# A language-model tower on one core: 257-column embedding product, 128-column transform table, another order of steps in attention

### What does this kernel compute?

```python
freq_feat = jnp.concatenate([real_rot, imag_rot], axis=-1)
x = freq_feat @ fte_w + fte_b
x = x * jnp.cos(pp) + jnp.roll(x, 1, axis=-1) * jnp.sin(pp)
residual = x
x_ft = jnp.fft.rfft(xb, axis=2, norm='ortho')     # xb: x in 8 blocks of 32 channels
xm = x_ft[:, :, :nm, :]                           # nm = 32 modes
...                                               # mixing of modes, inverse transform, layernorms, GELU MLP
h = h + _L0_attn_ref(_layernorm(h, axis=-1), L0_attn_Wqkv, L0_attn_Wproj)   # causal, 16 heads of 16
h = h + _L0_ffn_ref(_layernorm(h, axis=-1), L0_ffn_w_gate, L0_ffn_w_up, L0_ffn_w_down)   # FP4 blocks, SiLU
```

### What does the change do?

The embedding matrix becomes 257 columns wide: the last channel stands once more in front, so that columns 0 to 255 are the rolled product and columns 1 to 256 the plain one. VectorE reads both as two overlapping views of the same bank, with the sines first and the cosines second. The transform table holds its 64 columns twice, and ScalarE takes the first 64 of each half. GpSimd gathers straight from the token table, without a copy of the indices, on eight semaphores and in an unrolled loop. In attention, TensorE's steps and ScalarE's copies are reordered.

```diff
-        dft = sb("dft", [P, MC])
+        dft = sb("dft", [P, P])
...
-        w_embed = sb("w_embed", [FEAT + 1, 2 * D])
-        phase_cs = sb("phase_cs", [P, 2 * D])
+        w_embed = sb("w_embed", [FEAT + 1, D + 1])
+        phase_sc = sb("phase_sc", [P, 2, D])
...
-        def gather(pool, i, slot):
-
-            s = slot % 2
-            after(pool, gathered[s], (i - s) * 8)
-            nc.gpsimd.tensor_copy(idx[s][:, :], tokens[:, bass.ds(i, 1)]).then_inc(idx_ready, 1)
-            pool.wait_ge(idx_ready, i + 1)
+        def gather(pool, i):
+            after(pool, gathered[i % GATHERS], (i // GATHERS) * 16)
             after(pool, feats_turned, i - RING + 1)
-            hold(pool, passed_pool)
-            nc.gpsimd.indirect_dma_start(out=feats[slot][:, :], out_offset=None, in_=a["table"],
-                                         in_offset=bass.IndirectOffsetOnAxis(ap=idx[s][:, :], axis=0)
-                                         ).then_inc(gathered[s], 16)
+            nc.gpsimd.indirect_dma_start(out=feats[i % RING][:, :], out_offset=None, in_=a["table"],
+                                         in_offset=bass.IndirectOffsetOnAxis(ap=tokens[:, i:i + 1], axis=0)
+                                         ).then_inc(gathered[i % GATHERS], 16)
...
-                step(v.tensor_copy(w_embed[:, D + 1:2 * D], w_embed[:, 0:D - 1]))
-                step(v.tensor_copy(w_embed[:, D:D + 1], w_embed[:, D - 1:D]))
+                step(v.tensor_copy(w_embed[:, 0:1], w_embed[:, D:D + 1]))
...
-                with pool.Fori(1, B // RING) as r:
-                    for slot in range(RING):
-
-                        gather(pool, r * RING + slot, slot)
+                for i in range(RING, B):
+                    gather(pool, i)
...
-                                   ps_dft[s][:, 0:HALVES * MC].rearrange("p (m b) -> p m b", b=1)).then_inc(spec_written, 1)
+                                   ps_dft[s][:, 0:HALVES * P].rearrange("p (h m) -> p h m", h=HALVES)[:, :, 0:MC]).then_inc(spec_written, 1)
...
-                    nc.tensor.matmul(ps_emb[s][:, :], feats_t[s][:, :], w_embed[:, :], start=True, stop=True).then_inc(embedded, 1)
+                    nc.tensor.matmul(ps_emb[s][:, 0:D + 1], feats_t[s][:, :], w_embed[:, :], start=True, stop=True).then_inc(embedded, 1)
...
-                        last = nc.tensor.matmul(ps_dft[s][:, h * MC:(h + 1) * MC], emb[s][:, h * P:(h + 1) * P], dft[:, :],
+                        last = nc.tensor.matmul(ps_dft[s][:, h * P:(h + 1) * P], emb[s][:, h * P:(h + 1) * P], dft[:, :],
...
-                    nc.vector.tensor_tensor(rotated[s][:, :], ps_emb[s][:, :], phase_cs[:, :], ALU.mult).then_inc(phase_applied, 1)
+                    rolled = ps_emb[s][:, 0:D]
+                    both = bass.AP(rolled.tensor, rolled.offset, [list(rolled.ap[0]), [1, 2], [1, D]])
+                    nc.vector.tensor_tensor(rotated[s][:, :, :], both, phase_sc[:, :, :], ALU.mult).then_inc(phase_applied, 1)
...
-            TURN = {"k": (3, 2), "o": (6, 1), "y": (7, 1), "q": (3, 2), "qm0": (4, 1), "v": (2, 1), "qm1": (4, 1), "x": (1, 1)}
+            TURN = {"k": (3, 2), "y": (7, 1), "o": (6, 1), "q": (3, 2), "qm0": (4, 1), "v": (2, 1), "qm1": (4, 1), "x": (1, 1)}
...
-                run_steps(act, B, [(3, take_k), (6, take_o), (7, take_y), (3, take_q), (4, take_qm(0)), (2, take_v), (4, take_qm(1)),
+                run_steps(act, B, [(3, take_k), (7, take_y), (6, take_o), (3, take_q), (4, take_qm(0)), (2, take_v), (4, take_qm(1)),
...
-                run_steps(pe, B, [(4, scores(0)), (4, scores(1)), (3, turn_k), (6, turn_o), (2, project_qk), (7, turn_y), (7, project_out),
-                                  (3, turn_q), (4, turn_qm(0)), (2, project_v), (5, values(range(0, 4))), (4, turn_qm(1)),
+                run_steps(pe, B, [(4, scores(0)), (4, scores(1)), (3, turn_k), (2, project_qk), (7, turn_y), (6, turn_o), (7, project_out),
+                                  (3, turn_q), (5, values(range(0, 4))), (4, turn_qm(0)), (2, project_v), (4, turn_qm(1)),
```

More of the change, by code:

```diff
@@ L160, in tower @@
         tokens = fb("tokens", [P, B], I32)
-        idx = [fb(f"idx{s}", [P, 1], I32) for s in range(2)]
-        tokens_loaded, idx_ready = sem("tokens_loaded"), sem("idx_ready")
-        gathered = [sem(f"gathered{s}") for s in range(2)]
+        tokens_loaded = sem("tokens_loaded")
+        GATHERS = 8
+        gathered = [sem(f"gathered{s}") for s in range(GATHERS)]
         feats_turned = sem("feats_turned")
-        def gather(pool, i, slot):
-            s = slot % 2
-            after(pool, gathered[s], (i - s) * 8)
-            nc.gpsimd.tensor_copy(idx[s][:, :], tokens[:, bass.ds(i, 1)]).then_inc(idx_ready, 1)
-            pool.wait_ge(idx_ready, i + 1)
+        def gather(pool, i):
+            after(pool, gathered[i % GATHERS], (i // GATHERS) * 16)
             after(pool, feats_turned, i - RING + 1)
-            hold(pool, passed_pool)
-            nc.gpsimd.indirect_dma_start(out=feats[slot][:, :], out_offset=None, in_=a["table"],
-                                         in_offset=bass.IndirectOffsetOnAxis(ap=idx[s][:, :], axis=0)
-                                         ).then_inc(gathered[s], 16)
+            nc.gpsimd.indirect_dma_start(out=feats[i % RING][:, :], out_offset=None, in_=a["table"],
+                                         in_offset=bass.IndirectOffsetOnAxis(ap=tokens[:, i:i + 1], axis=0)
+                                         ).then_inc(gathered[i % GATHERS], 16)
         with ExitStack() as ph:
@@ L243, in _ @@
                 sp.dma_start(pos[:, :], a["pos_phases"][0:T, :]).then_inc(loaded_embed, 16)
-                sp.dma_start(w_embed[FEAT:FEAT + 1, 0:D], a["fte_b"].rearrange("(o d) -> o d", o=1)).then_inc(loaded_tables, 16)
+                sp.dma_start(w_embed[FEAT:FEAT + 1, 1:D + 1], a["fte_b"].rearrange("(o d) -> o d", o=1)).then_inc(loaded_tables, 16)
                 sp.dma_start(ident[:, :], c["ident"]).then_inc(loaded_tables, 16)
@@ L293, in _ @@
                 act.wait_ge(setup_chain, 21)
-                nc.scalar.activation(phase_cs[:, D:2 * D], reduced[:, :], ACT.Sin)
-                nc.scalar.activation(phase_cs[:, 0:D], folded[:, :], ACT.Sin).then_inc(act_chain, 1)
+                nc.scalar.activation(phase_sc[:, 0, :], reduced[:, :], ACT.Sin)
+                nc.scalar.activation(phase_sc[:, 1, :], folded[:, :], ACT.Sin).then_inc(act_chain, 1)
                 act.wait_ge(loaded_mlp, 16 * MLP_LOADS)
@@ L312, in _ @@
                 for i in range(RING):
-                    gather(pool, i, i)
+                    gather(pool, i)
             def tile_jobs():
@@ L376, in _ @@
                 step(v.tensor_scalar(feat_re[:, :], feat_re[:, :], small[:, 14:15], None, ALU.mult))
-                step(v.scalar_tensor_tensor(out=w_embed[0:FEAT, 0:D], in0=feat_im[:, :], scalar=small[:, 15:16],
+                step(v.scalar_tensor_tensor(out=w_embed[0:FEAT, 1:D + 1], in0=feat_im[:, :], scalar=small[:, 15:16],
                                             in1=feat_re[:, :], op0=ALU.mult, op1=ALU.add))
                 dve.wait_ge(loaded_tables, 16 * TABLES)
-                step(v.tensor_copy(w_embed[:, D + 1:2 * D], w_embed[:, 0:D - 1]))
-                step(v.tensor_copy(w_embed[:, D:D + 1], w_embed[:, D - 1:D]))
+                step(v.tensor_copy(w_embed[:, 0:1], w_embed[:, D:D + 1]))
                 def quantise(x2, n):
@@ L439, in tower @@
             feats_t = [tb(f"feats_t{s}", [FEAT + 1, P]) for s in range(2)]
-            rotated = [tb(f"rotated{s}", [P, 2 * D]) for s in range(2)]
+            rotated = [tb(f"rotated{s}", [P, 2, D]) for s in range(2)]
             emb = [tb(f"emb{s}", [P, D]) for s in range(2)]
@@ L484, in write_spectrum @@
                     act.wait_ge(dft_done, i + 1)
-                    nc.scalar.copy(spectrum[:, :, :, bass.ds(i, 1)].rearrange("p h m b -> p (h m) b"),
-                                   ps_dft[s][:, 0:HALVES * MC].rearrange("p (m b) -> p m b", b=1)).then_inc(spec_written, 1)
+                    nc.scalar.copy(spectrum[:, :, :, bass.ds(i, 1)].rearrange("p h m b -> p h (m b)"),
+                                   ps_dft[s][:, 0:HALVES * P].rearrange("p (h m) -> p h m", h=HALVES)[:, :, 0:MC]).then_inc(spec_written, 1)
                 run_steps(act, B, [(0, evacuate_feats), (2, write_spectrum)], 2)
@@ L495, in turn_feats @@
                     s = n % 2
-                    pe.wait_ge(gathered[s], (i - s) * 8 + 16)
+                    pe.wait_ge(gathered[n % GATHERS], (i - n % GATHERS) * (16 // GATHERS) + 16)
                     after(pe, feats_t_ready, i - 1)
@@ L527, in rotate @@
                     after(dve, res_stored[s], (i - s) * 8)
-                    nc.vector.tensor_tensor(emb[s][:, :], rotated[s][:, 0:D], rotated[s][:, D:2 * D], ALU.add).then_inc(emb_ready, 1)
+                    nc.vector.tensor_tensor(emb[s][:, :], rotated[s][:, 1, :], rotated[s][:, 0, :], ALU.add).then_inc(emb_ready, 1)
```

(2 more changed lines are left out.)

### What does the profiler show before the change?

One profiled execution on the slowest core, in us unless ns is written; L12 is line 12 of the kernel. 1 busy time (PEld: TensorE's weight loads), 2 busy tenths in 40 slices (PEclk: granted clock), 3 DMA queues, 4 the chain that ended last, 5 costly groups with the idle time before them and its releaser, 6 DMA issues. The chain is left out here.

```text
span 4312.7 us, 83570 instructions
## 1 busy us (share of the span) xinstructions
PE 3953.4 (92%) x23492; PEld 2891.5 (67%) x23492; DVE 3276.3 (76%) x6686; ACT 1930.0 (45%) x3604; POOL 1667.2 (39%) x1983
## 2 busy tenths in 40 slices
PE   2999689999999699999999999999979999999999
PEld 1666578888888466666666666666656666666666
DVE  5444467777776577777777777777769999999998
ACT  1222044444444355555555555555544444444444
POOL 5441044444444433333333333333323434344433
PEclk8555799999999899999999999999999999999999
DMA  3221111111111100000000000000011111111111
GB/s 96 62 62 52 27 39 40 39 39 39 39 39 35 46 27 29 29 29 29 29 29 29 29 29 29 29 29 29 28 32 46 45 46 45 46 45 46 45 46 40
DMA packets 191793, 169.26 MB, mean 39 GB/s; under 512 B 36849, under 2 KB 188402, under 8 KB 191474
## 3 DMA queue, kind: packets, MB, share of 16 engines
q1 hardware_dynamic: 181426, 156.06, 11.8%
q10 hardware_dynamic: 6208, 8.20, 0.6%
q0 software_dynamic: 4096, 4.20, 0.5%
HBM read 99.05 MB, written 69.34 MB: 39 GB/s over the span
## 5 line engine op out<-in xcount | busy, mean ns | idle before, releaser
L1451 PE MATMUL ps_gu<-w_gu,ff_xqt 128*128 128x352 f32 x2048 | 641.3, 466 | 0.9 <-ACT ff_xqt L1410 0.9
L1451 PEld LDWEIGHTS ps_gu<-w_gu,ff_xqt 128*128 128x128 f32 x2048 | 380.4, 191 | 203.8 <-issue 3.0
L1020 POOL TENSOR_SCALAR_AFFINE_SELECT at_probs<-at_probs 128x2048 f32<-128x2048 f32 x128 | 256.6, 2005 | 623.2 <-ACT at_probs L1091 623.2
L1107 PE MATMUL ps_tr<-ident,at_stack 128*128 128x128 f32 x3072 | 433.7, 277 | 35.8 <-ACT at_qt L1035 32.2
L1107 PEld LDWEIGHTS ps_tr<-ident,at_stack 128*128 128x128 f32 x3072 | 343.2, 141 | 107.1 <-ACT at_qt L1035 55.3
L1248 DVE TENSOR_REDUCE at_neg_max<-ps_s 128x8 f32<-128x1024 f32 x256 | 313.5, 1225 | 104.6 <-PE ps_s L1164 103.3
L1477 PE MATMUL ps_dn<-w_dn,ff_hqt 128*128 128x256 f32 (+1 forms) x1536 | 379.2, 389 | 1.9 <-ACT ff_hqt L1434 1.9
L723 ACT ACTIVATE hidh<-ps_h,b1g 128x512 fp32r<-128x512 f32 x256 | 176.5, 689 | 415.9 <-PE ps_h L776 415.9
L1477 PEld LDWEIGHTS ps_dn<-w_dn,ff_hqt 128*128 128x128 f32 (+1 forms) x1536 | 281.8, 190 | 98.6 <-issue 42.6
L835 DVE TENSOR_TENSOR hidl<-ps_h,hidh 128x512 fp32r<-128x512 f32 x256 | 175.6, 686 | 216.6 <-ACT ps_h L725 185.1
L789 PE MATMUL ps_y<-w2h,hidh 128*128 128x256 f32 x1024 | 286.5, 280 | 0.7 <-DVE x L849 0.7
(11 more groups left out here) (224 smaller groups left out, 9767.5 us busy)
## 6 DMA issues: line engine op xcount, KB each, us to landing
residual<-emb SPq DMA_DIRECT2D x128, 128.0 KB, 1.7
res_in<-residual SPq DMA_DIRECT2D x32, 512.0 KB, 4.3
mixed<-h_out SPq DMA_DIRECT2D x32, 512.0 KB, 3.2
at_h_in<-mixed SPq DMA_DIRECT2D x128, 128.0 KB, 2.0
at_h_again<-mixed SPq DMA_DIRECT2D x128, 128.0 KB, 2.2
attended<-at_h_new SPq DMA_DIRECT2D x128, 128.0 KB, 2.0
ff_h_in<-attended SPq DMA_DIRECT2D x128, 128.0 KB, 2.0
ff_h_again<-attended SPq DMA_DIRECT2D x128, 128.0 KB, 2.1
```

The lines of the kernel that those rows point to most:

```text
L1020: nc.gpsimd.affine_select(out=probs[s][:, :, :], in_=probs[s][:, :, :], compare_op=ALU.is_ge, fill=0.0, base=0, pattern=[[0, N_HEAD], [1, ...
L1107: last = nc.tensor.transpose(ps_t[:, bank_of(what, n, i, s), k, :], tile, ident[:, :])
L1451: last = nc.tensor.matmul(ps_gu[:, n, 0:HALF], xqt[s][:, k, :], w_gu[:, k, n * HALF:(n + 1) * HALF], start=(k == 0), stop=(k == HALVES - 1))
```

### How fast was the old version?

| | before |
|---|---|
| time, median of 3 runs | 4314.35 us (4314.04 to 4316.25) |
| profiled execution, its own time | 4314.44 us |
| its span in the trace | 4312.7 us |
| TensorE busy | 3953.4 us, 92% |
| VectorE busy | 3276.3 us, 76% |
| ScalarE busy | 1930.0 us, 45% |
| GpSimd busy | 1667.2 us, 39% |
| granted TensorE clock, mean | 0.945 of full |

### Did it help?

Run time went down by 6.5%.

The changed kernel takes 4036.25 us (median of 4 runs, 4024.74 to 4037.43) against 4314.19 us. The ratio is 0.935, with a 95% interval of 0.9332 to 0.9367: 278 us less.

The account below looks back on a forecast made before the run. TensorE was taken to set the pace of both stages, embedding and attention. Savings of 155 (embedding) + 10 (setup) + 75 (attention) = 240 us off 4314 gave 4074 us, range 4005 to 4170.

Parts of the forecast that it names:

- the turn at the unchanged clock: Embedding: with the narrower product and wider transform at 1.2 GHz, a turn takes 1.92 us instead of 2.67, saving 95 us.
- the clock would rise with the denser stream: Embedding: TensorE's denser stream is granted 2.4 GHz, held likelier than staying at 1.2 GHz, with short relapses.
- The turn at 2.4 GHz: Embedding: TensorE needs 0.96 us, VectorE's pair at 1.11 us bounds the turn at about 1.2 us; 188 us saved.
- 155 us saved: Embedding: the saving counted for the whole stage, with the higher clock held likelier and short relapses.
- The setup was to end 10 us earlier: Setup: GpSimd's first 32 gathers, without index copies, no longer hold the stage; 10 us saved.
- Attention was put at 0.6 us a turn: Attention: the new order fills TensorE's waits of 0.95 us a turn, less about 0.35 us; 75 us over 128 turns.
- The new wait: Attention: the second score transposition, coming sooner, waits for VectorE's 2.8 us sequence, about 0.35 us a turn.
- The strongest way to the other side: Whole kernel: low clock, gathers no faster and longer waits of the value products together give 4340 us; slower 0.03.
- A clock that stays low: Embedding, first part of the strongest way to the other side: the clock stays at 1.2 GHz.
- Gathers that go no faster than a turn of 2.67 us even without the copies: Embedding, second part of the strongest way to the other side: gathers without copies still pace each turn at 2.67 us.
- The moved value products do wait longer than they cover: Attention, third part of the strongest way to the other side: they wait 0.2 us more per turn than they cover.

### Why was the prediction right?

The forecast was 4074 us; it came to 4036. The direction held, and in each stage the mechanism that was named was at work. The difference lies mostly in attention, where 103.9 us were saved and 75 forecast. That the embedding stage came out to 2 us is in part luck, as the steps below show.

The main cause is the clock in the embedding stage, together with the shorter product. Before, TensorE was busy for nearly all of the stage, and the granted clock was 0.50 of full: 2.67 us a sequence, 343.1 us in all. With the change the clock is at 2.4 GHz for most of it and the stage takes 186.3 us, 156.8 us less of the 277.4. Undoing each half alone shows what each does:

| embedding stage, us | table 64 columns | table 128 columns |
|---|---|---|
| product 512 columns | 343.1 (kernel before, 1.2 GHz) | 213.4 (mostly 2.4 GHz) |
| product 257 columns | 236.0 (1.2 GHz) | 186.3 (mostly 2.4 GHz) |

The wide table, which gives TensorE more to do, brings the clock with either product: it saves 130 us with the wide one and 50 us with the narrow one. The narrow product does not bring it, and saves 107 us at the lower clock and 27 us at the higher. So the two gains don't add: each shortens the same time. (The kernel before also has the old gathers, but TensorE was busy for nearly all of its stage, so they did not hold it; and with the old gathers put back into the changed kernel the clock still rose, to 1.00 of full from 140 to 180 us.) That the clock rises with 128 columns is shown; what in them makes the chip grant it is not.

Step by step:

- With the shorter product and the wider transform, the turn at the unchanged clock was put at 1.92 us. In the first turns after the change, still at 1.2 GHz, one turning of rows follows the other after 89.49 - 87.56 = 1.93 us. Right.

```profile
87.56 0.42 PE L491 MATMUL ps_ft<-ident,feats 128*64 128x128 f32 x1
...
89.49 0.42 PE L491 MATMUL ps_ft<-ident,feats 128*64 128x128 f32 x1
```

- That the clock would rise with the denser stream was held likelier than not, and it rose. Which of the two widths would bring it the forecast did not say; the wider transform does. The turn at 2.4 GHz was put at about 1.2 us, by VectorE's busy time alone. It is 1.34 us: VectorE's 1.11 us are not packed, because product and transform stand in one order on TensorE: in every second turn the transform waits 0.37 us for VectorE's sum, and VectorE 0.38 us for the product behind it. Mis-sized by 0.14 us, 18 us over 128 turns; 128 x 1.34 = 172 us, and the other 15 us of the stage are left for the start at the low clock and the relapses.
- The stage was counted at 155 us saved, 33 us under the 188 us of a turn of 1.2 us, to allow for relapses; 156.8 us were measured. No row stood behind the 33 us. The turn cost 18 us more than forecast, and start and relapses about 18 us less than allowed: the two errors cancel, which is luck.
- The setup was to end 10 us earlier without the index copies; it ended 16.1 us earlier. With the old gathers put back alone (copies, two semaphores and loop) the stage again began at 99.6 us. But this was less than half of what they cost: in the faster stage the old gathers come too late as well, 26 us more. The forecast had counted the new gathers as harmless in the stage, and they are: there TensorE never waits for one.
- Attention was put at 0.6 us a turn, 75 us. It is 1709.1/127 - 1605.2/127 = 0.82 us, 103.9 us. The step that was mis-sized is the price of a wait. The forecast took 0.95 us of idle time off and put about 0.35 us on. The new wait was there, at 0.30 us. But TensorE's busy time per turn fell too. In 1300 us from the middle of the stage, in the kernel before and in the changed one with the value products put back, in whose traces matmuls and weight loads are as many there, but for two:

```profile
1600.00:2900.00 1300.00, 1209.35 (x9244) 846.80 (x9244) 1009.56 (x2119) 686.96 (x1253) 458.20 (x580) 1.00 0.09 29
1400.00:2700.00 1300.00, 1271.09 (x9892) 907.84 (x9890) 1127.78 (x2269) 735.16 (x1341) 490.65 (x619) 1.00 0.10 31
```

At 13.46 and 12.58 us a turn, that is 12.52 us busy before and 12.30 after, and 0.94 us idle before and 0.28 after. So of 0.88 us saved a turn, 0.66 is idle time and 0.22 busy time. The matmuls are the same, and their lengths add up to 14.77 us a turn before and 14.72 after; so they overlap more than they did. The likely reason is that a wait also cuts the overlap of one matmul's end with the next one's start; this was argued from the sums, with matmul ends that the profile models, and not isolated.

- That moving the value products ahead trades one wait for another was foreseen: the forecast counted the wait of 0.24 us that the move removes and the one of 0.35 us that it brings. With that move undone alone the kernel took 4025.61 us, no slower than 4036.25 us. The new order of the key, projection, y and o steps earns it all.

The strongest way to the other side had three parts. A clock that stays low was real: with the transform at 64 columns it stays low (4086.26 us). Gathers that go no faster than a turn of 2.67 us even without the copies were not: TensorE waits for none of them in the stage, and only with the old gathers put back does it wait (4080.02 us). The moved value products do wait longer than they cover, by 0.30 - 0.24 = 0.06 us a turn and not 0.2.

### What carries over to other kernels?

Read the granted clock of a stage before counting its instructions: a stage in which TensorE is 100% busy at half clock may gain from a matmul made wider, and the test is one run with that width alone. When an engine gets faster, look at what runs ahead of it (here the gathers): what was hidden at 2.67 us a turn cost 26 us in a stage of 1.34 us a turn. Waits taken out of a dense stream of matmuls were worth more here than their idle time (0.88 us a turn against 0.66), so count such waits with a margin.

### What did the runs show of the hardware?

Before, TensorE was busy for nearly all of 343 us and was granted 1.2 GHz all that time. With 64-column transforms the clock stayed low for both widths of the product: with 257 columns every instruction of the product took 635 ns or more, against 382 ns at the full clock. The Trainium skill, "TensorE: Matmul & The Clock Gate", Part 1, says that activity releases the throttle and that a busy engine is granted the full rate. This case's trace does not agree, if busy is what the profile counts as busy: 100.00 us of 100 with a clock of 0.50 before; the measurement decides.

The three relapses in the changed kernel each come with a stall of TensorE, and each stall with a store: VectorE's sum had waited 1.26 to 1.70 us for an earlier store of the residual to free its buffer, as in the timeline:

```profile
116.28 0.42 DVE L522 TENSOR_TENSOR emb<-rotated 128x256 f32<-128x256 f32 x1 [1.46 <-DMA residual<-emb]
...
116.76 1.22 PE L505 MATMUL ps_dft<-dft,emb 128*128 128x128 f32 x4 [1.23 <-DVE emb L522]
```

TensorE then stood for 1.23 us, and the transform after it took 1.22 us where it had taken 0.71. The other two stalls were of 1.57 and 1.47 us. But a stall of that length does not always bring the lower clock: with the old order of attention put back, which leaves this stage as it is, TensorE stood for 1.59 us and went on at the full clock.

```profile
115.45 0.71 PE L505 MATMUL ps_dft<-dft,emb 128*128 128x128 f32 x4 [1.59 <-DVE emb L522]
```

So stalls stood before the falls, and what decides is open. A third buffer for the sum was not tried.

A trace can lose the record of the lower clock: with the 64-column table it printed 1.00 over a stage whose product instructions all took 635 ns or more. One of seven runs of the kernel before points to the same loss: it lists a mean clock of 0.989 where the other six list 0.944 or 0.945, at 4314.2 us where they take 4313.6 to 4316.5. The same page of the Trainium skill, under "Seeing it yourself", warns that the clock's events in a trace have been unreliable, and these runs agree.
